# The difference tiles go from GpSimd to VectorE, and the last pair's output is added on chip

**Profiler page.** How to read it: one execution, slowest core, us unless ns; L and a number is a source line. 1 busy time by engine, 2 the same in 40 slices (tenths; PEclk the granted TensorE clock), 3 DMA queues, 4 the chain that set the end, 5 groups by cost and what they waited for, 6 DMA issues and landing times.

```text
span 378.1 us, 4676 instructions; the slowest of 8 cores (370.8 to 378.1 us)
## 1 busy us (share of the span) xinstructions
PE 358.3 (95%) x1572; PEld 294.3 (78%) x1572; DVE 311.1 (82%) x539; ACT 236.5 (63%) x376; POOL 123.1 (33%) x109
## 2 busy tenths in 40 slices
PE   8999999999999999999999999999999979899960
PEld 6877888888888888888888888788888857788850
DVE  1799899999999999996689889997987989985320
ACT  2579866864867445554253669888777497895320
POOL 0040733000029920057852144123421535222220
PEclk9999999999999999999999999999999999999995
DMA  7999996305003313313300033366668477666785
GB/s 172 343 335 295 321 322 188 131 11 200 25 0 111 102 58 120 124 46 111 113 0 0 2 111 111 113 85 86 82 84 166 57 95 117 94 78 75 181 167 86
DMA packets 24936, 46.45 MB, mean 123 GB/s; under 512 B 2256, under 2 KB 2512, under 8 KB 24912
## 3 DMA queue, kind: packets, MB, share of 16 engines
q1 hardware_dynamic: 19152, 35.66, 30.0%
q0 software_dynamic: 5760, 10.49, 20.8%
HBM read 18.88 MB, written 27.26 MB: 122 GB/s over the span
## 4 chain that ended last, share of the span: by engine, by line
PE 74%; DVE 10%; issue 4%; SPq 4%; DMA 3%; ACT 2%; POOL 1%; DVEq 0%; ACTq 0%
PE acc L606 25%; PE acc L608 25%; PE acc L607 25%; SPq L449 4%; DMA ring<-x 3%; DVE x_parts L966 1%; DVE ring L1034 1%; DVE t L1004 1%; DVE input_stats L888 1%; POOL out L570 1%; ACT ring L723 1%; ACT x_parts L674 1%; DVE x_parts L964 1%; DVE held L1015 1%; DVE third_sum L1015 1%
## 5 line engine op out<-in xcount | busy, mean ns | idle before, releaser
L606 PE MATMUL acc<-x_parts,w_lo 128*128 128x512 f32 x388 | 151.2, 390 | 0.9 <-DVE w_lo L956 0.7
L608 PE MATMUL acc<-x_parts,w_hi 128*128 128x512 f32 x388 | 151.0, 389 | 0.0
L607 PE MATMUL acc<-x_parts,w_hi 128*128 128x512 f32 x388 | 151.0, 389 | 0.0
L606 PEld LDWEIGHTS acc<-x_parts,w_lo 128*128 128x128 f32 x388 | 72.8, 188 | 17.1 <-DVE x_parts L1027 1.5
L660 ACT ACTIVATE x_parts<-ring,moments 128x512 fp32r<-128x512 f32 x79 | 54.1, 717 | 49.8 <-PE acc L608 32.6
L1027 DVE SCALAR_TENSOR_TENSOR x_parts<-ring,moments,x_parts 128x512 fp32r<-128x512 f32 x88 | 78.1, 916 | 8.4 <-ACT x_parts L660 6.5
L607 PEld LDWEIGHTS acc<-x_parts,w_hi 128*128 128x128 f32 x388 | 72.8, 188 | 15.1
L608 PEld LDWEIGHTS acc<-x_parts,w_hi 128*128 128x128 f32 x388 | 72.8, 188 | 15.1
L570 POOL DMA_DIRECT2D out<-ring x40 | 36.3, 1126 | 97.7 <-issue 52.2
L896 DVE BATCH_NORM_STATS2 sum_stats<-ring 128x6 f32<-128x512 f32 x64 | 40.5, 675 | 4.0 <-POOL ring L499 4.0
L1034 DVE TENSOR_TENSOR ring<-ring,acc 128x512 f32<-128x512 f32 x47 | 30.1, 678 | 12.4 <-ACT acc L723 12.4
(11 more groups left out here) (93 smaller groups left out, 430.1 us busy)
## 6 DMA issues: line engine op xcount, KB each, us to landing
ring<-x SPq DMA_DIRECT2D x64, 256.0 KB, 11.4
out<-ring SPq DMA_DIRECT2D x15, 1024.0 KB, 5.1
out<-ring POOLq DMA_DIRECT2D x40, 256.0 KB, 5.3
w_raw<-w SPq DMA_DIRECT2D x8, 256.0 KB, 11.2
out<-ring SPq DMA_DIRECT2D x3, 256.0 KB, 3.3
out<-ring SPq DMA_DIRECT2D x2, 128.0 KB, 5.5
bias<-b SPq DMA_DIRECT2D x1, 4.0 KB, 11.3
```

The source lines that it names most:

```text
L606: pe.matmul(bank, w_of(u, k, o, 1), x_hi(s), start=opens(u, k), stop=False, skip_group_check=resumes(u, k))
L607: pe.matmul(bank, w_of(u, k, o, 0), x_lo(s), start=False, stop=False, skip_group_check=resumes(u, k))
L608: pe.matmul(bank, w_of(u, k, o, 0), x_hi(s), start=False, stop=closes(u, k), skip_group_check=resumes(u, k)).then_inc(steps_done, 1)
```

**Timings so far.**

| what | value |
|---|---|
| time, 3 runs | 382.35 us median (381.08 to 397.83) |
| profiled execution: its time, its span on the slowest core (core 3) | 379.87 us, 378.1 us |
| spans of the cores | 370.8 to 378.1 us |
| PE busy, PE granted clock of core 3 | 358.3 us (95%), 0.986 |
| DVE, ACT, POOL busy | 311.1 us (82%), 236.5 us (63%), 123.1 us (33%) |
| adding DMAs by GpSimd's queue, `out<-ring` | 40 of 256 KB, 5.3 us median from issue to landing |
| last unit's plain stores by SyncE's queue | 3 of 256 KB, 3.3 us; 2 of 128 KB, 5.5 us |

**Computes.**

```python
def _gn(v, G=32, eps=1e-5):
    B_, H_, W_, C_ = v.shape
    g = v.reshape(B_, H_, W_, G, C_ // G)
    m = jnp.mean(g, axis=(1, 2, 4), keepdims=True)
    s = jnp.var(g, axis=(1, 2, 4), keepdims=True)
    return ((g - m) / jnp.sqrt(s + eps)).reshape(v.shape)
...
def conv(X, W, b):
    return jnp.tanh(jnp.einsum('btsd,do->btso', X, W) + b)
...
x = x + conv(gn(x), L0_W, L0_b)
x = x + conv(gn(x), L1_W, L1_b)
```

**Patch.** VectorE computes `t1` (two subtractions for each pair). For the first pair it does so while it splits the shared weights, for later pairs in the middle of the pair before. The last pair (28 and 29) is taken out of `BY_DMA`: its layer-0 values are no longer stored ahead, its tanh is no longer written over `ring`, VectorE adds its eight blocks in the plain unit behind it, and SyncE stores each chunk with one plain DMA. In ScalarE's list, the copy of `t3`'s first bank moves between two high parts.

```diff
-BY_DMA = tuple(v for u in SHARED for v in (u, u + 1))
+BY_DMA = tuple(v for u in SHARED[:-1] for v in (u, u + 1))
 ...
 # GpSimd
-            def make_t1(u):
-
-                if pair(u):
-                    pool.wait_ge(lo_ready, item_count[SHARED[pair(u) - 1], ("t1", 1)])
-                else:
-                    pool.wait_ge(shared_lo_ready, W_SPLITS_OF_T1)
-                for j in range(2):
-                    pool.tensor_tensor(t1[:, j], ring[:, j, chunk_of(u + 1)], ring[:, j, chunk_of(u)], ALU.subtract)\
-                        .then_inc(t1_ready, 1)
-
-            make_t1(SHARED[0])
             pool.wait_ge(first_stored, 16 * len(BY_DMA))
             for u, o in dma_outputs:
-                if u in SHARED[:-1] and o == 0:
-                    make_t1(SHARED[pair(u) + 1])
                 pool.wait_ge(tanh_done, output_count[u, o])
                 pool.dma_start(out[chunk_of(u), o], ring[:, o, chunk_of(u)], accum_op=ALU.add).then_inc(dma_added, 16)
 ...
 # ScalarE, during_pair
-                highs_at(n + 14, n + 16)
+                high_at(n + 14)
                 keep_product(u, "t3", 0)
+                high_at(n + 15)
 ...
 # VectorE
+            def make_t1(u):
+
+                if pair(u):
+                    dve.wait_ge(lo_ready, item_count[SHARED[pair(u) - 1], ("t1", 1)])
+                else:
+                    dve.wait_ge(shared_lo_ready, W_SPLITS_OF_T1)
+                for j in range(2):
+                    dve.tensor_tensor(t1[:, j], ring[:, j, chunk_of(u + 1)], ring[:, j, chunk_of(u)], ALU.subtract)\
+                        .then_inc(t1_ready, 1)
 ...
 # VectorE, during_plain
                 if u - 2 in SHARED:
                     combine(u - 2, "c12", 0)
                     combine(u - 2, "c12", 1)
+                    if u - 2 == SHARED[-1]:
+                        add_each((u - 2, 0), (u - 2, 1), (u - 2, 2))
 ...
                 if u + 2 == SHARED[0]:
-                    low_shared_w(0, W_SPLITS_OF_SUMS)
+                    low_shared_w(0, W_SPLITS_OF_T1)
+                    make_t1(u + 2)
+                    low_shared_w(W_SPLITS_OF_T1, W_SPLITS_OF_SUMS)
 ...
                 lows_at(n + 8, n + 11)
+                if u - 2 == SHARED[-1]:
+                    add_each((u - 1, 2), (u - 2, 3), (u - 1, 3), (u - 1, 0), (u - 1, 1))
 ...
 # VectorE, during_pair
                 lows_at(n + 8, n + 12)
+                if u in SHARED[:-1]:
+                    make_t1(SHARED[pair(u) + 1])
                 combine(u, "c11", 0)
```

**Predicted.** The prediction saw GpSimd's queue of adding DMAs as a tail of some 13 us behind TensorE, which hardly waits. It took 6 us for the tail and 3 for TensorE, 9 us from 382.35 us: 373 us, range 369 to 377.5.

**Outcome.** The kernel now needs 4.3% less time.

The changed kernel takes 0.957 of the time of the kernel before (95% interval 0.948 to 0.966); a second set of runs gave 0.956 (0.945 to 0.967). Its median over four runs was 377.12 us (364.11 to 417.96) beside 382.5 us. The profiled one took 364.11 us, beside 379.87 us before.

What follows compares the result with a forecast made beforehand.

Steps and rivals of the forecast that it cites:

- I count 6 us: End of the kernel: without the last pair's adding DMAs, GpSimd's tail goes and the end is 370 to 372 us.
- At most 4.6 us; I count 3: Layer 1: TensorE can gain only its recorded waits behind VectorE and ScalarE, at most 4.6 us; 3 us counted.
- Moving t1 removes a collision: VectorE beside GpSimd's t1: two low parts took 4.67 us against 1.42; VectorE gains some 2 us a pair.
- worth a few tenths: ScalarE's list: the new place of the copy of t3's first bank gains a few tenths of a us.
- fit in VectorE's idle time: Last pair's eight adds on VectorE, 0.69 us each, fit in its 6.3 us of idle time before 352.8 us.
- The other cores have little tail: Rival at the kernel's end: cores at 370.8 to 376.7 us keep half the tail; 377 us, chance 0.36 within 2%.

**Why the prediction was wrong.**

The direction and both places were right: the tail behind TensorE, and TensorE's waits in layer 1. Both sizes were too small, and for the waits the mechanism was only a part of it.

**The main cause.** The end of a core was the later of two things: GpSimd's queue of adding DMAs, which on the slowest core ran some 12 us past VectorE's last add, and TensorE's chain, which had lost 5.8 us in layer 1. The change cuts both. With the in-memory adds of the last pair put back alone, the kernel took 374.31 us; with `t1` given back to GpSimd alone, 371.17 us; the whole change takes 366.42 us, the kernel before 379.81 us (366.42 was taken in another set of runs than the other three; against the kernel before of its own set it is 0.956). Each half by itself brings 1.5 to 1.8%, the two together 4.3%: whichever was left set the end.

**"I count 6 us" for the tail: mis-sized, 9.9 us.** The prediction let the plain store land 3.3 to 5.5 us after VectorE's last add, by the medians of the kernel before. Those stores had run beside the adding DMAs that the change removes. Without them the span ends 2.1 us after the last add (359.77 + 0.42 = 360.19 us, span 362.3 us). With the last pair added in memory again, the two 128 KB stores of the slowest core took 4.9 us, against 1.7 us without. A duration read beside the traffic that goes away is not the duration after.

**"At most 4.6 us; I count 3" for TensorE: mis-sized, and the bound was no bound.** It was 5.9 us on the slowest core. The 4.6 us were TensorE's recorded waits in layer 1. But a matmul lasts 0.39 us and a new one starts each 0.22 us, so each stop costs more than the idle time in the records: the overlap is lost as well, and the first matmul after a stop took 0.47 to 0.53 us. The starts that are missing against full pace, 6 between 235 and 255 us and 20 between 295 and 325 us, give 5.8 us at 0.22 us each, nearly all of the 5.9.

**"Moving t1 removes a collision": true, but not all of it.** The prediction said that GpSimd's subtractions stretch what VectorE does beside them, 4.67 us for two operations in place of 1.42, and that TensorE can gain by it. On four of the eight cores of the kernel before this is the whole story of a stop of 2 us: on core 6, say, ScalarE never waited for `t1` in layer 1, but two operations of VectorE took 4.88 us beside it, ScalarE then stood 2.88 us for VectorE, and TensorE 2.05 us for ScalarE. The Trainium skill, "SBUF — State Buffer", section "Who interferes with whom", says that a VectorE instruction with two SBUF inputs contends with a GpSimd instruction that reads SBUF, and calls the port pair that they share an exclusive lock. The trace agrees: two VectorE subtractions that took 1.28 us elsewhere took 4.56 us beside 3.25 us of GpSimd's, which is about the sum of the two.

What the prediction missed is that on the other four cores, the slowest among them, `t1` was also late. It stood in GpSimd's list behind adding DMAs, which the queue let through in groups, with up to 7.6 us between them on the slowest core, while ScalarE, which works in order, stood 4.51 us for it and had TensorE's copies behind that. With `t1` still on GpSimd but some four DMAs earlier in the list, for three pairs only, the kernel took 366.38 us in place of 371.17, although VectorE was stretched to 4.56 us; TensorE had 133 of 134 starts between 295 and 325 us (median of the cores), where `t1` at the old place left 118.5. That move made `t1` punctual and also put the collision at other moments, so it does not tell the two apart.

The collision with `t1` punctual was measured by useless subtractions on GpSimd beside VectorE's own `t1`: 369.06 and 370.36 us. Against the kernel of the same set of runs that has VectorE's `t1` and no such subtractions (the one with the last pair's adds put back), TensorE's last matmul ended 3.8 us later in the median of the cores; 2.7 us of that lie between 235 and 255 us, where VectorE had no idle time, and 0.8 us between 295 and 325 us. These subtractions stretched VectorE less than `t1` did (from 292 us on 3.84 us at most for two operations, in the kernel before up to 5.12 us). How the time that the kernel before lost is shared between collision and lateness stays open.

**The new place of ScalarE's copy of `t3`'s first bank, "worth a few tenths": about right.** With the old order put back alone TensorE lost one start, 0.2 us, between 235 and 255 us, and the times show nothing.

**The last pair's eight adds "fit in VectorE's idle time": right.** They cost nothing; TensorE has no wait in layer 1, and on the slowest core VectorE was done with them at 345.8 us, before it took up the next unit's outputs at 346.9 us.

**"The other cores have little tail", so half of the tail may stay: it did not.** Behind the last matmul lay 5.1 to 11.8 us on the other cores of the kernel before, and 3.0 to 3.3 us in the changed one. The core with the shortest tail, which ended at 370.8 us, still ends 9.2 us earlier: 2.0 us of that are its tail and 7.2 us TensorE's, the term that was counted as 3.

**What to carry to other kernels.**

Where an engine both computes and issues DMAs, try the work that another engine waits for ahead of the issues that can stall, or elsewhere: the place in the list was worth 4.8 us, with no instruction more or less. When two things end within some microseconds of each other, price the change against both: each half alone gave under 2% here, both gave 4.3%. Look at every core, as the slowest may stop for another reason than half of the rest. And count starts of matmuls in a stretch, not idle time, to know what TensorE lost.

**What the runs showed of the hardware.**

A stop of TensorE can cost clock as well. On core 2 of the kernel before, TensorE stood for 2.05 us behind a copy of ScalarE; after that the granted clock was 0.50, the 1.2 GHz level, for over 3 us. On core 0 a stop of 2.29 us was followed by a clock of 1.00, so not every such stop does it. The windows of core 2, with the columns of the stretches above:

```profile
318.00:319.00 1.00, 0.33 (x1) 0.30 (x2) 1.00 (x3) 1.00 (x3) 0.87 (x2) 1.00 0.81 29
319.00:320.00 1.00, 1.00 (x4) 0.80 (x3) 1.00 (x3) 1.00 (x3) 0.29 (x1) 0.50 0.60 49
320.00:321.00 1.00, 1.00 (x4) 0.81 (x3) 1.00 (x2) 0.85 (x2) 0.47 (x1) 0.50 1.20 121
321.00:322.00 1.00, 1.00 (x4) 0.71 (x4) 1.00 (x3) 0.02 (x1) 0.41 (x1) 0.50 0.65 117
322.00:323.00 1.00, 1.00 (x5) 0.81 (x4) 1.00 (x2) 1.00 (x2) 0.00 (x0) 0.80 1.21 211
```

Matmuls lasted 0.63 us there, in place of 0.39. Three of the eight cores have a mean of 0.94 between 295 and 325 us and one has 0.96, so that they lost more starts than the idle time says (core 2 had 110 of 134, so it lost 5.4 us, with 2.9 us idle). The slowest core was not among them; its mean clock of 0.986 comes from the stretch behind its last matmul. With `t1` given back to GpSimd, two cores had a mean of 0.94 and 0.96 between 295 and 325 us, and these two ended last, at 368.1 and 369.0 us, the others by 366.8 us.

GpSimd's queue issued 40 adding DMAs of 256 KB between 244.3 and 373.5 us, one in 3.3 us on average, though each landed 5.3 us after its issue (median). At the end it had fallen far behind the work: on the slowest core the last tanh that it carries was ready at 346.6 us, seven DMAs were still to be issued, and the last went out 27 us later, so the queue took nearly 4 us for each, though all that they carry was ready.
